# A last layer normalisation made by halves of the node tiles, in a four-layer graph network on eight cores

## The chip, the cores and the metric

The kernel runs on all 8 NeuronCores of one Trainium2 chip. Each core has TensorE (PE), VectorE (DVE), ScalarE (ACT), GpSimd (POOL) and SyncE (SP), which here issues all DMAs. The cores don't exchange data. The metric is the device time of one execution on the slowest core, in microseconds; lower is better.

## What is computed

Sixteen graphs of 512 nodes with 128 features pass four layers, each with a residual sum and a layer normalisation over the features. The change touches what stands behind the last layer: a gated mix and the fourth normalisation.

```python
def _layernorm(x, axis=-1, eps=1e-05):
    m = jnp.mean(x, axis=axis, keepdims=True)
    v = jnp.var(x, axis=axis, keepdims=True)
    return (x - m) / jnp.sqrt(v + eps)

# end of the fourth layer (_L3_gnn_ref)
    r = jax.nn.sigmoid(gi_r + gh_r)
    z = jax.nn.sigmoid(gi_z + gh_z)
    nn_ = jnp.tanh(gi_n + r * gh_n)
    return (1.0 - z) * nn_ + z * x
...
    x = _layernorm(x + _L3_gnn_ref(x, adj, ...), axis=-1)
    return x
```

## The kernel before

Each core works on two graphs, called graph 0 and graph 1, staggered so that one graph's small steps lie under the other's products. Each engine executes one list of stages, written out by hand at the end of its block (`run([...])`); engines meet at counting semaphores. Nothing reorders the stages: an engine that waits holds everything behind it in its list.

The last layer's state is kept transposed, features on partitions and 512 nodes along a row, and is blended there in two halves of 256 nodes. For graph 1, VectorE's list ends so: `y4_cand` for halves 0 and 1 (L1286; each needs ScalarE's tanh of that half), `y4` for halves 0 and 1 (L1292, which makes the sum that is to be normalised), `y4_stats` (L1022), `norm_variance` (L1033, L1035), seven stages `norm_root` (L1047 to L1062, nine instructions) and `result_last` (L1304).

TensorE's `transpose_y4` (L1823) waits for a half's `y4` and turns two 128x128 blocks, so that nodes lie on partitions. The four node tiles land in two PSUM banks of the graph, two tiles in each (`result_tile`). `y4_stats` waits for a half's transposes and takes the statistics of its two tiles. `norm_variance` makes mean and variance of all four tiles (four aggregations and one instruction over four columns). `norm_root` forms the inverse root by a polynomial on four columns, each stage waiting for the one before by VectorE's own step counter, and the last stage signals `norm_last_done`.

Then the result is applied: ScalarE's `result_first` writes tiles 0 and 1 (L727), VectorE's `result_last` tiles 2 and 3 (L1304). For graph 0 ScalarE writes all four (`result_first`, and `result_rest` at L886). SyncE's `result_store` (L352) stores two tiles in one DMA of 128 KB: four stores in all, in the order graph 0 half 0, graph 0 half 1, graph 1 half 0, graph 1 half 1. Each waits for its tiles' semaphore. After the last, SyncE waits until all four have landed (L361).

Of the kernel before, what the change touches and what calls it, by code (L numbers as in the profile page):

```python
# [38 lines left out]
T = N // P  # L39
# [89 lines left out]
def adj_resnorm(nc, x, xT, adj, adjT, weights, edges, biases, consts, out):  # L129
    ctx = ExitStack()  # L130
    with ctx:
# [119 lines left out]
        def result_tile(b, t):  # L251

            return tiles(b.bank[t // HT])[:, t % HT]

# [53 lines left out]
        def _(sp):  # L308
# [38 lines left out]
            def result_store(g, half):  # L347
                last_half = ("result_last_done", 1) if g == GRAPHS - 1 else ("result_first_done", T * (g + 1))
                done, count = last_half if half else ("result_first_done", T * g + HT)
                t = slice(HT * half, HT * (half + 1))  # L350
                sp.wait_ge(s[done], count)
                sp.dma_start(out[g].rearrange("(t p) c -> p t c", p=P)[:, t], graph[g].result[:, t])\  # L352
                    .then_inc(s["stored"], 16)
# [256 lines left out]
        def _(act):  # L610
# [271 lines left out]
            def result_rest(g):  # L882
                b = graph[g]
                act.wait_ge(s["norm_last_done"], g + 1)
                for t in range(HT, T):
                    nc.scalar.activation(b.result[:, t], result_tile(b, t), ACT.Identity, scale=b.rstd[3][:, t:t + 1],  # L886
                                         bias=b.shift[3][:, t:t + 1]).then_inc(s["result_first_done"], 1)
# [23 lines left out]
                (gru_reset, 1, 0), (gru_reset, 1, 1), (gru_update, 1), (gru_cand, 1, 0), (gru_cand, 1, 1),  # L911
                (result_first, 0), (result_rest, 0), (result_first, 1)])

# [3 lines left out]
        def _(dve):  # L917
# [109 lines left out]

            def norm_variance(g, k):

                b = graph[g]  # L1030
                dve.wait_ge(dve_step, norm_at[g, k])
                for t in range(T):
                    step(v.bn_aggr(b.mean_var[k][:, t], b.stats[k][:, t]))  # L1033
                stepped()
                norm_at[g, k] = step(v.tensor_scalar(b.variance[k], b.mean_var[k][:, :, 1],  # L1035
                                                     LN_EPS * NORM_SCALE[k] ** 2, ROOT / NORM_GAIN[k] ** 2, ALU.add,
                                                     ALU.mult))

            def norm_root(g, k, i):


                b = graph[g]
                var, a, d = b.variance[k], b.root_a[k], b.root_d[k]
                y, c = b.root_y[k][:], b.root_c[k][:]
                dve.wait_ge(dve_step, norm_at[g, k])
                if i == 0:
                    ins = v.tensor_scalar(y.bitcast(I32), var.bitcast(I32), -0.5, RSQRT_SEED, ALU.mult, ALU.add)  # L1047
                elif i == 1:
                    ins = v.tensor_tensor(a, var, y, ALU.mult)
                elif i == 2:  # L1050
                    step(v.tensor_tensor(c, a, y, ALU.mult))
                    ins = v.tensor_tensor(a, a, y, ALU.mult)
                elif i == 3:
                    step(v.scalar_tensor_tensor(out=d, in0=a, scalar=ROOT_A1, in1=c, op0=ALU.add, op1=ALU.mult))
                    ins = v.scalar_tensor_tensor(out=a, in0=a, scalar=ROOT_A2, in1=c, op0=ALU.add, op1=ALU.mult)
                elif i == 4:
                    ins = v.scalar_tensor_tensor(out=y, in0=d, scalar=ROOT_B1, in1=y, op0=ALU.add, op1=ALU.mult)
                elif i == 5:
                    ins = v.scalar_tensor_tensor(out=b.rstd[k][:], in0=a, scalar=ROOT_B2, in1=y, op0=ALU.add,
                                                 op1=ALU.mult)  # L1060
                else:
                    v.scalar_tensor_tensor(out=b.shift[k][:], in0=b.mean_var[k][:, :, 0], scalar=-1.0,  # L1062
                                           in1=b.rstd[k][:], op0=ALU.mult, op1=ALU.mult)\
                        .then_inc(s[NORM_DONE[k]], 1)
                    return
                norm_at[g, k] = step(ins)

# [232 lines left out]
            def result_last(g):  # L1300
                b = graph[g]
                dve.wait_ge(s["norm_last_done"], g + 1)
                for t in range(HT, T):
                    ins = v.tensor_scalar(b.result[:, t], result_tile(b, t), b.rstd[3][:, t:t + 1],  # L1304
                                          b.shift[3][:, t:t + 1], ALU.mult, ALU.add)
                ins.then_inc(s["result_last_done"], 1)

# [33 lines left out]
                (norm_root, 0, 3, 6), (n_pre, 1, 0), (n_pre, 1, 1), (n_pre_sum, 1, 0), (n_pre_sum, 1, 1),  # L1341
                (update_part, 1), (y4_cand, 1, 0), (y4_cand, 1, 1), (y4, 1, 0), (y4, 1, 1), (y4_stats, 1, 0),
                (y4_stats, 1, 1), (norm_variance, 1, 3), (norm_root, 1, 3, 0), (norm_root, 1, 3, 1),
                (norm_root, 1, 3, 2), (norm_root, 1, 3, 3), (norm_root, 1, 3, 4), (norm_root, 1, 3, 5),
                (norm_root, 1, 3, 6), (result_last, 1)])


# [557 lines left out]
```

## Time and profile before

| what | value |
|---|---|
| time, median of 3 runs | 134.18 us (133.88 to 134.19) |
| time of the profiled execution | 134.98 us |
| span of its slowest core (core 2) | 133.2 us |
| spans of all cores | 130.4 to 133.2 us |
| TensorE / VectorE / ScalarE / GpSimd busy | 109.5 / 94.9 / 81.3 / 70.9 us |

The span goes from the first to the last instruction of a core; the profiled execution's own time lies 1.8 us above it. Times inside the trace are microseconds from the span's start. A matmul's end is modelled; starts and the ends on the other engines are recorded.

### The profile page before, as it was taken

The numbers are of one execution on the slowest core, as the hardware profiler recorded it, in microseconds if no ns is written. First come the engines' busy times: TensorE is split into PE (matmuls) and PEld (weight loads), VectorE is DVE, ScalarE is ACT, GpSimd is POOL, SyncE is SP. The second block draws the span as 40 slices with busy tenths as digits, with TensorE's granted clock in tenths as the row PEclk, the third lists the DMA queues.
The fourth block names the chain that finished last, engine by engine and source line by source line (L and its number), as shares of the span: only waits on it lengthen the run. The fifth ranks groups of instructions, "written<-read, shape, count | busy, mean of one in ns | idle before, by whom it ended". The sixth has DMA issues, their size and how long they took to land.

```text
span 133.2 us, 2208 instructions; the slowest of 8 cores (130.4 to 133.2 us)
## 1 busy us (share of the span) xinstructions
PE 109.5 (82%) x729; PEld 67.2 (50%) x729; DVE 94.9 (71%) x275; ACT 81.3 (61%) x178; POOL 70.9 (53%) x119
## 2 busy tenths in 40 slices
PE   0964999899879999999959679699999999998200
PEld 0914844566337544553635137578984548553100
DVE  4003966999999998798699928853392829986980
ACT  0029787990567987687476495577778655344620
POOL 6027983999269029933733418898769634400000
PEclk9999999999999999999999999999999999999955
DMA  3799999940000000000000000000000000000112
GB/s 49 136 305 272 327 308 339 323 195 2 0 2 0 0 5 0 0 0 0 0 5 2 0 0 0 0 5 0 0 5 0 0 0 0 0 5 0 37 44 81
DMA packets 4716, 8.15 MB, mean 61 GB/s; under 512 B 320, under 2 KB 2624, under 8 KB 4576
## 3 DMA queue, kind: packets, MB, share of 16 engines
q1 hardware_dynamic: 4704, 8.00, 20.0%
q8 instruction: 6, 0.10, 0.3%
q14 instruction: 6, 0.05, 0.2%
HBM read 7.48 MB, written 0.52 MB: 60 GB/s over the span
## 4 chain that ended last, share of the span: by engine, by line
PE 63%; DVE 14%; ACT 6%; DMA 5%; issue 5%; POOL 3%; SPq 1%; ACTq 0%; DVEq 0%; POOLq 0%
PE psum L1370 19%; PE psum L1366 6%; PE psum L1365 6%; DMA const_sb<-in_consts_dram 5%; PE psum L1360 5%; PE psum L1361 4%; PE psum L1430 3%; PE psum L1409 3%; DVE stats L1022 2%; PE psum L1356 2%; PE psum L1355 2%; PE psum L1354 2%; PE psum L1383 2%; ACT pair_hi L613 1%; PE psum L1760 1%
## 5 line engine op out<-in xcount | busy, mean ns | idle before, releaser
L382 POOL TENSOR_TENSOR w_lo<-w_raw,w_hi 128x544 f16<-128x544 f32 (+4 forms) x9 | 12.1, 1351 | 11.3 <-ACT w_raw L613 11.3
L382 POOL TENSOR_TENSOR a_lo<-a_in,a_hi 128x512 f16<-128x512 f32 x8 | 10.2, 1271 | 7.2 <-ACT a_hi L613 7.2
L1366 PE MATMUL psum<-h_hi,w_lo 128*128 128x256 f16 (+1 forms) x52 | 11.7, 272 | 0.0
L1365 PE MATMUL psum<-h_hi,w_hi 128*128 128x256 f16 (+1 forms) x52 | 11.7, 273 | 0.0
L613 ACT ACTIVATE pair_hi<-psum 128x256 f16<-128x256 f32 (+1 forms) x15 | 6.8, 477 | 7.1 <-PE psum L1370 5.9
L1360 PE MATMUL psum<-at_hi,pair_hi 128*128 128x512 f16 x24 | 9.1, 380 | 0.7 <-ACT pair_hi L741 0.5
L1370 PE MATMUL psum<-at_hi,pair_lo 128*128 128x512 f16 x32 | 9.2, 379 | 0.0
L1361 PE MATMUL psum<-at_lo,pair_hi 128*128 128x512 f16 x24 | 9.1, 379 | 0.0
L1208 DVE SCALAR_TENSOR_TENSOR a_in<-psum,at_in 128x512 f32<-128x512 f32 x8 | 5.4, 686 | 5.2 <-ACT psum L829 5.0
L1087 DVE TENSOR_REDUCE row<-psum 128x128 f32<-128x896 f32 x8 | 8.7, 1083 | 0.1
L727 ACT ACTIVATE pair_hi<-row,shift,rstd 128x128 f16<-128x128 f32 x16 | 6.6, 482 | 3.0 <-DVE shift L1062 3.0
L935 DVE SCALAR_TENSOR_TENSOR pair_lo<-psum,pair_hi 128x512 f16<-128x512 f32 x9 | 6.2, 684 | 2.9 <-ACT pair_hi L613 2.9
L952 DVE CAST rows_hi<-rows_f 128x896 f16<-128x896 f32 x1 | 0.6, 627 | 9.4 <-ACT rows_f L673 9.4
L1360 PE MATMUL psum<-w_hi,pair_hi 128*128 128x256 f16 (+1 forms) x32 | 6.3, 246 | 0.9 <-ACT pair_hi L772 0.9
L673 ACT ACT_TABLE_LOAD x1 | 1.3, 1283 | 9.1 <-DMA const_sb<-in_consts_dram 9.1
L1070 DVE TENSOR_SCALAR row<-row,rstd,shift 128x128 f32<-128x128 f32 x20 | 6.6, 397 | 0.1
L1370 PE MATMUL psum<-h_lo,w_hi 128*128 128x256 f16 (+1 forms) x52 | 6.5, 272 | 0.0
L1361 PE MATMUL psum<-w_lo,pair_hi 128*128 128x256 f16 (+1 forms) x32 | 6.2, 246 | 0.0
L1389 PE MATMUL psum<-two 16*128 16x128 f32 x14 | 3.4, 428 | 3.4 <-DMA two<-in_edges_dram 3.4
L613 ACT ACTIVATE w_hi<-w_raw 128x544 f16<-128x544 f32 (+4 forms) x9 | 6.0, 692 | 0.0
L1409 PE MATMUL psum<-const_sb,at_in 128*128 128x128 f32 x16 | 3.6, 423 | 2.9 <-ACT rows_f L673 2.9
L382 POOL TENSOR_TENSOR pair_lo<-two,pair_hi 128x512 f16<-128x512 f32 x2 | 2.3, 1154 | 6.6 <-ACT two L772 4.5
(249 smaller groups left out, 370.1 us busy)
## 6 DMA issues: line engine op xcount, KB each, us to landing
w_raw<-in_weights_dram SPq DMA_DIRECT2D x1, 2050.0 KB, 16.3
at_in<-in_adjT_dram SPq DMA_DIRECT2D x4, 512.0 KB, 9.5
a_in<-in_adj_dram SPq DMA_DIRECT2D x2, 512.0 KB, 10.8
bias_sb<-in_biases_dram SPq DMA_DIRECT2D x1, 578.0 KB, 11.3
row<-in_x_dram SPq DMA_DIRECT2D x2, 256.0 KB, 10.8
out_dram<-row SPq DMA_DIRECT2D x4, 128.0 KB, 2.3
w_raw<-in_weights_dram SPq DMA_DIRECT2D x1, 448.0 KB, 10.8
row<-in_xT_dram SPq DMA_DIRECT2D x1, 256.0 KB, 10.8
```

What stands on the lines that cost most here:

```text
L382: return nc.gpsimd.tensor_tensor(dst, src, hi, ALU.subtract)
L613: return nc.scalar.activation(dst, src, ACT.Copy, scale=scale)
L727: nc.scalar.activation(dst[:, t], src[:, t], ACT.Identity, scale=b.rstd[k][:, t:t + 1], bias=b.shift[k][:, t:t + 1]).then_inc(s[done], 1)
L935: return v.scalar_tensor_tensor(out=dst, in0=src, scalar=scale, in1=hi, op0=ALU.mult, op1=ALU.subtract)
L1070: ins = v.tensor_scalar(dst[:, t], src[:, t], b.rstd[k][:, t:t + 1], b.shift[k][:, t:t + 1], ALU.mult, ALU.add)
L1087: v.tensor_reduce(graph[g].y1[:, t], seven.rearrange("p (r c) -> p c r", r=NREL), AX_X, ALU.max)\
L1360: nc.tensor.matmul(dst, hi, other[0], start=start, stop=False)
L1361: nc.tensor.matmul(dst, hi, other[1], start=False, stop=False)
L1365: nc.tensor.matmul(dst, weights[0], hi, start=start, stop=False)
L1366: nc.tensor.matmul(dst, weights[1], hi, start=False, stop=False)
L1370: return nc.tensor.matmul(dst, left, right, start=False, stop=stop)
L1409: last = nc.tensor.transpose(tile(b.a_src[:, t], row), tile(b.at_in[:, row], t), ident_f)
```

## The change

For graph 1 alone, VectorE makes variance and root separately for tiles 0 and 1 and for tiles 2 and 3, and the stages of the two halves alternate in its list. `y4` of the second half now stands behind the statistics of the first. ScalarE's `result_rest` is called for graph 1 too, for tile 2, and VectorE's `result_last` keeps tile 3 only. `norm_last_done` is signalled twice for graph 1, and ScalarE waits for the first signal before tiles 0 and 1, ScalarE and VectorE for the second before tiles 2 and 3. The last store waits for tiles up to 2 and, separately, for tile 3. For both graphs the four transposed tiles lie in banks 0, 0, 1 and 2 instead of 0, 0, 1 and 1, each at a column slot of its own.

```diff
         def result_tile(b, t):
-            return tiles(b.bank[t // HT])[:, t % HT]
+            return tiles(b.bank[(0, 0, 1, 2)[t]])[:, t % HT]
...
             def result_store(g, half):
-                last_half = ("result_last_done", 1) if g == GRAPHS - 1 else ("result_first_done", T * (g + 1))
-                done, count = last_half if half else ("result_first_done", T * g + HT)
+                last = half and g == GRAPHS - 1
+                sp.wait_ge(s["result_first_done"], T * g + (HT + HT * half if not last else T - 1))
+                if last:
+                    sp.wait_ge(s["result_last_done"], 1)
                 t = slice(HT * half, HT * (half + 1))
-                sp.wait_ge(s[done], count)
...
             def result_rest(g):
-                b = graph[g]
-                act.wait_ge(s["norm_last_done"], g + 1)
-                for t in range(HT, T):
+                b, last = graph[g], g == GRAPHS - 1
+                act.wait_ge(s["norm_last_done"], g + 2 if last else g + 1)
+                for t in range(HT, T - 1 if last else T):
...
-                (result_first, 0), (result_rest, 0), (result_first, 1)])
+                (result_first, 0), (result_rest, 0), (result_first, 1), (result_rest, 1)])
...
-            def norm_variance(g, k):
+            def norm_tiles(part):
+                return slice(0, T) if part is None else slice(HT * part, HT * (part + 1))
+
+            def norm_variance(g, k, part=None):
-                b = graph[g]
+                b, some = graph[g], norm_tiles(part)
                 dve.wait_ge(dve_step, norm_at[g, k])
-                for t in range(T):
+                for t in range(T)[some]:
                     step(v.bn_aggr(b.mean_var[k][:, t], b.stats[k][:, t]))
                 stepped()
-                norm_at[g, k] = step(v.tensor_scalar(b.variance[k], b.mean_var[k][:, :, 1],
+                norm_at[g, k, part] = step(v.tensor_scalar(b.variance[k][:, some], b.mean_var[k][:, some, 1],
...
-            def norm_root(g, k, i):
+            def norm_root(g, k, i, part=None):
-                var, a, d = b.variance[k], b.root_a[k], b.root_d[k]
-                y, c = b.root_y[k][:], b.root_c[k][:]
-                dve.wait_ge(dve_step, norm_at[g, k])
+                b, some = graph[g], norm_tiles(part)
+                var, a, d = b.variance[k][:, some], b.root_a[k][:, some], b.root_d[k][:, some]
+                y, c = b.root_y[k][:, some], b.root_c[k][:, some]
+                dve.wait_ge(dve_step, norm_at[g, k, part])
...
             def result_last(g):
                 b = graph[g]
-                dve.wait_ge(s["norm_last_done"], g + 1)
-                for t in range(HT, T):
-                    ins = v.tensor_scalar(b.result[:, t], result_tile(b, t), b.rstd[3][:, t:t + 1],
-                                          b.shift[3][:, t:t + 1], ALU.mult, ALU.add)
-                ins.then_inc(s["result_last_done"], 1)
+                dve.wait_ge(s["norm_last_done"], g + 2)
+                v.tensor_scalar(b.result[:, T - 1], result_tile(b, T - 1), b.rstd[3][:, T - 1:], b.shift[3][:, T - 1:],
+                                ALU.mult, ALU.add).then_inc(s["result_last_done"], 1)
...
-                (update_part, 1), (y4_cand, 1, 0), (y4_cand, 1, 1), (y4, 1, 0), (y4, 1, 1), (y4_stats, 1, 0),
-                (y4_stats, 1, 1), (norm_variance, 1, 3), (norm_root, 1, 3, 0), (norm_root, 1, 3, 1),
-                (norm_root, 1, 3, 2), (norm_root, 1, 3, 3), (norm_root, 1, 3, 4), (norm_root, 1, 3, 5),
-                (norm_root, 1, 3, 6), (result_last, 1)])
+                (update_part, 1), (y4_cand, 1, 0), (y4, 1, 0), (y4_cand, 1, 1), (y4_stats, 1, 0), (y4, 1, 1),
+                (norm_variance, 1, 3, 0), (norm_root, 1, 3, 0, 0), (norm_root, 1, 3, 1, 0), (y4_stats, 1, 1),
+                (norm_root, 1, 3, 2, 0), (norm_variance, 1, 3, 1), (norm_root, 1, 3, 3, 0), (norm_root, 1, 3, 0, 1),
+                (norm_root, 1, 3, 4, 0), (norm_root, 1, 3, 1, 1), (norm_root, 1, 3, 5, 0), (norm_root, 1, 3, 2, 1),
+                (norm_root, 1, 3, 6, 0), (norm_root, 1, 3, 3, 1), (norm_root, 1, 3, 4, 1), (norm_root, 1, 3, 5, 1),
+                (norm_root, 1, 3, 6, 1), (result_last, 1)])
```

## Rows read from the trace of the kernel before

**Rows 1.** The view of the cores: span and mean granted TensorE clock.
```profile
core 0: 130.4 us, clock 0.965
...
core 2: 133.2 us, clock 0.976
```

**Rows 2.** The chain that ended last, core 2, from 121 us: start, us, what.
```profile
121.56 0.23 PE psum L1370
...
125.98 0.90 DVE stats L1022 x4
```

**Rows 3.** Timeline, core 2, the blend: start, us, engine, line, operation, out<-in.
```profile
124.37 0.42 DVE L1286 SCALAR_TENSOR_TENSOR row<-two,row 128x256 f32<-128x256 f32 x1
...
125.04 0.41 DVE L1292 SCALAR_TENSOR_TENSOR at_in<-at_lo,row 128x256 f32<-128x256 f32 x1
...
125.37 0.42 DVE L1292 SCALAR_TENSOR_TENSOR at_in<-at_lo,row 128x256 f32<-128x256 f32 x1
```

**Rows 4.** Timeline, core 2: first pair of transposes, first and later statistics.
```profile
125.51 0.44 PE L1823 MATMUL psum<-const_sb,at_in 128*128 128x128 f32 x2 [2.86 <-DVE at_in L1292]
...
125.98 0.30 DVE L1022 BATCH_NORM_STATS2 stats<-psum 128x6 f32<-128x128 f32 x1 [0.19 <-PE psum L1823]
...
126.40 0.47 DVE L1022 BATCH_NORM_STATS2 stats<-psum 128x6 f32<-128x128 f32 x2
```

**Rows 5.** Timeline, core 2: aggregation, variance and root of graph 1.
```profile
126.91 0.39 DVE L1033 BATCH_NORM_AGGREGATE psum<-stats 128x2 f32<-128x6 f32 x4
127.33 0.17 DVE L1035 TENSOR_SCALAR psum<-psum 128x4 f32<-128x4 f32 x1
127.53 0.16 DVE L1047 TENSOR_SCALAR root_y<-psum 128x4 int32<-128x4 int32 x1
...
127.93 0.16 DVE L1051 TENSOR_TENSOR root_c<-psum,root_y 128x4 f32<-128x4 f32 x1
128.01 0.16 DVE L1052 TENSOR_TENSOR psum<-psum,root_y 128x4 f32<-128x4 f32 x1
...
128.87 0.16 DVE L1062 SCALAR_TENSOR_TENSOR shift<-psum,rstd 128x4 f32<-128x4 f32 x1
```

**Rows 6.** Timeline, core 2: graph 0's root, with other work between its steps.
```profile
119.96 0.16 DVE L1052 TENSOR_TENSOR psum<-psum,root_y 128x4 f32<-128x4 f32 x1
120.03 0.68 DVE L935 SCALAR_TENSOR_TENSOR at_lo<-psum,at_hi 128x512 f16<-128x512 f32 x1
...
120.63 0.16 DVE L1054 SCALAR_TENSOR_TENSOR psum<-psum,root_c 128x4 f32<-128x4 f32 x1
```

**Rows 7.** Timeline, core 2: application of graph 1 and SyncE's last two stores.
```profile
129.06 0.46 ACT L727 ACTIVATE row<-psum,shift,rstd 128x128 f32<-128x128 f32 x1 [3.22 <-DVE shift L1062]
129.06 0.81 ACT L727 ACTIVATE row<-psum,shift,rstd 128x128 f32<-128x128 f32 x2 [3.22 <-DVE shift L1062]
129.39 0.40 DVE L1304 TENSOR_SCALAR row<-psum,rstd,shift 128x128 f32<-128x128 f32 x1
129.90 0.37 SPq L352 DMA_DIRECT2D out_dram<-row  x1
...
130.31 0.47 SPq L352 DMA_DIRECT2D out_dram<-row  x1
```

**Rows 8.** Timeline, core 4 and core 2: all four transposes, then the statistics.
```profile
124.40 0.97 PE L1823 MATMUL psum<-const_sb,at_in 128*128 128x128 f32 x4 [2.87 <-DVE at_in L1292]
124.88 1.03 DVE L1022 BATCH_NORM_STATS2 stats<-psum 128x6 f32<-128x128 f32 x4 [0.20 <-PE psum L1823]
...
125.51 0.77 PE L1823 MATMUL psum<-const_sb,at_in 128*128 128x128 f32 x4 [2.86 <-DVE at_in L1292]
125.98 0.89 DVE L1022 BATCH_NORM_STATS2 stats<-psum 128x6 f32<-128x128 f32 x4 [0.19 <-PE psum L1823]
```

**Rows 9.** Windows, core 2: stretch, length, busy of five engines, granted clock, DMA share, GB/s.
```profile
126.60:126.80 0.20, 0.00 (x0) 0.00 (x0) 0.20 (x2) 0.00 (x0) 0.00 (x0) 0.97 0.12 31
126.80:127.00 0.20, 0.00 (x0) 0.00 (x0) 0.17 (x2) 0.00 (x0) 0.00 (x0) 0.50 0.96 282
```

More of the change, by code:

```diff
@@ L1026, in _ @@
             NORM_DONE = ("x1_norm_done", "x2_norm_done", "x3_norm_done", "norm_last_done")
-            def norm_variance(g, k):
-                b = graph[g]
+            def norm_tiles(part):
+                return slice(0, T) if part is None else slice(HT * part, HT * (part + 1))
+            def norm_variance(g, k, part=None):
+                b, some = graph[g], norm_tiles(part)
                 dve.wait_ge(dve_step, norm_at[g, k])
-                for t in range(T):
+                for t in range(T)[some]:
                     step(v.bn_aggr(b.mean_var[k][:, t], b.stats[k][:, t]))
                 stepped()
-                norm_at[g, k] = step(v.tensor_scalar(b.variance[k], b.mean_var[k][:, :, 1],
-                                                     LN_EPS * NORM_SCALE[k] ** 2, ROOT / NORM_GAIN[k] ** 2, ALU.add,
-                                                     ALU.mult))
-            def norm_root(g, k, i):
-                b = graph[g]
-                var, a, d = b.variance[k], b.root_a[k], b.root_d[k]
-                y, c = b.root_y[k][:], b.root_c[k][:]
-                dve.wait_ge(dve_step, norm_at[g, k])
+                norm_at[g, k, part] = step(v.tensor_scalar(b.variance[k][:, some], b.mean_var[k][:, some, 1],
+                                                           LN_EPS * NORM_SCALE[k] ** 2, ROOT / NORM_GAIN[k] ** 2,
+                                                           ALU.add, ALU.mult))
+            def norm_root(g, k, i, part=None):
[3 more added lines that the diff above has]
+                dve.wait_ge(dve_step, norm_at[g, k, part])
                 if i == 0:
@@ L1058, in norm_root @@
                 elif i == 5:
-                    ins = v.scalar_tensor_tensor(out=b.rstd[k][:], in0=a, scalar=ROOT_B2, in1=y, op0=ALU.add,
+                    ins = v.scalar_tensor_tensor(out=b.rstd[k][:, some], in0=a, scalar=ROOT_B2, in1=y, op0=ALU.add,
                                                  op1=ALU.mult)
                 else:
-                    v.scalar_tensor_tensor(out=b.shift[k][:], in0=b.mean_var[k][:, :, 0], scalar=-1.0,
-                                           in1=b.rstd[k][:], op0=ALU.mult, op1=ALU.mult)\
+                    v.scalar_tensor_tensor(out=b.shift[k][:, some], in0=b.mean_var[k][:, some, 0], scalar=-1.0,
+                                           in1=b.rstd[k][:, some], op0=ALU.mult, op1=ALU.mult)\
                         .then_inc(s[NORM_DONE[k]], 1)
                     return
-                norm_at[g, k] = step(ins)
+                norm_at[g, k, part] = step(ins)
             def normalize(b, k, dst, src, some):
```

## The prediction

> **What bounds the kernel now.** I read the cores first: all eight run the same program, core 2 is the longest with 133.2 us and core 0 the shortest with 130.4 us [rows 1]. Core 2 is the one profiled, so its end is the kernel's end. The view of the chain comes second, from 121 us on. It leaves TensorE with the last gate's product; after that it runs through VectorE, touches TensorE only for two transposes, and comes back to VectorE for 0.90 us of statistics [rows 2]. So in the last 11 us the limit is a chain of dependent small steps, and the reader should look in the timeline at *starts*, not at busy shares.
>
> The timeline of that tail reads as follows. The blend (L1286 twice, L1292 twice) is four instructions 0.33 us apart, from 124.37 to 125.37 [rows 3]. The first pair of transposes takes 0.44 us from 125.51, and the statistics run from 125.98 to 126.87, the second half's from 126.40 [rows 4]. Aggregation, variance and root take from 126.91 to 129.03 [rows 5]. Then ScalarE applies tiles 0 and 1 while VectorE applies tiles 2 and 3, from 129.06. ScalarE is done at 129.87 and VectorE at 129.79. SyncE issues the first store at 129.90 and the second at 130.31 [rows 7]: the second store's data was there half a microsecond earlier, and it stood behind the first in the one queue. From 130.31 to the end of the span at 133.2 there are 2.9 us of landing and of closing the program, which the change leaves alone. **The quantity to forecast is therefore the start of the last store.**
>
> **The change part by part.** Only graph 1's tail matters; graph 0's ends under graph 1's products.
>
> *Counts.* The variance and nine root instructions are made twice, on two columns instead of four: ten more on VectorE. VectorE gives up one applied tile and ScalarE gets it. Two aggregations stand with each half. The number of stores and their size stay.
>
> *Order.* VectorE's new order is cand 0, y4 0, cand 1, statistics 0, y4 1, then the first half's variance and roots 0 and 1, statistics 1, and the two chains interleaved. Three prices from the rows: an instruction that depends on the one before it starts 0.03 us after that one's end (127.33 + 0.17 to 127.53) [rows 5]; independent small ones start 0.08 us apart (127.93 to 128.01) [rows 5]; and one behind a wait that has already been satisfied also starts before its predecessor has ended (119.96 to 120.03, and 120.63 while the instruction of 120.03 runs to 120.71) [rows 6].
>
> *Working it through from 124.37 on core 2.*
> - cand 0 runs 124.37 to 124.79. y4 0 now follows the instruction it needs at once: 124.81 to 125.23, 0.22 earlier than the 125.45 of before. cand 1 starts at 125.15.
> - Transposes of half 0: 0.06 us after y4 0, as before [rows 3, 4], and 0.44 us long: 125.29 to 125.73. Statistics 0 start at 125.76 and 125.98 (some 0.2 us a tile [rows 4]). VectorE has nothing else from 125.48 on: it stands 0.28 us at the head of its queue. Behind that wait stands y4 1, and TensorE waits for y4 1.
> - y4 1 starts at 126.18 and ends at 126.59; before it ended at 125.79 [rows 3]. This is the price of the new order, 0.80 us for the second half. The transposes of half 1 start at 126.64.
> - Meanwhile the first half: aggregation 126.51 and 126.60, variance 126.79, root 0 at 126.99, root 1 at 127.18. VectorE could take statistics 1 at 127.26.
> - The second pair of transposes: on core 2 the granted clock is 1.00 until shortly before 126.80 and 0.50 after [rows 9], which is 2.4 and 1.2 GHz, and TensorE had by then done only four transposes since its last product. Before, the transposes were over. Now the second pair straddles that point or lies behind it. Core 4 shows the price, because there the clock fell amid the same four transposes: 0.97 us instead of 0.77, so some 0.64 us for the later pair, with the statistics 0.14 us longer [rows 8]. From below it is 0.44 us, from above twice that, 0.88 us. I take 0.64, the row in which it happens: end 127.28, statistics 1 at 127.31 and 127.53 instead of 126.40, **0.91 us late**.
> - Then root 2 of half 0 at 127.73 and 127.81, aggregation 127.89 and 127.97, variance of half 1 at 128.16. The pairs now alternate: root 3 of half 0 at 128.24 and 128.32; root 0 of half 1 at 128.40; then 128.51, 128.59, 128.70, 128.79 and 128.87; root 6 of half 0 at 128.95, ending 129.11. So the first half is finished 0.08 us *after* the whole was before (129.03). Root 3 of half 1 at 129.06 and 129.14, roots 4 to 6 at 129.33, 129.52 and 129.71, ending 129.87: 0.84 us later than before.
> - Application. ScalarE takes half 0 from 129.14 in two steps of 0.34 and 0.46 us [rows 7], done 129.94; first store at 129.97, against 129.90. ScalarE is free for tile 2 at 129.82 and waits to 129.90; VectorE takes tile 3 then. One tile each: done at 130.36 (0.46 us). SyncE came free of the first store at 130.38, so **the last store starts at 130.40, against 130.31**.
>
> In one sum: 0.84 us lost before the second half's last root; 0.34 us won because each engine applies one tile less at the end (0.46 instead of 0.81) [rows 7], and 0.41 us won because the last store no longer waits behind the first. Net +0.09 us. The result of graph 0 lies in three banks instead of two, with the same instructions and no new wait; it is hidden under graph 1's products from 117 to 121 us. If that cover were gone, it would still cost nothing that I can find. SyncE's last store has two waits instead of one, and nothing stands behind it but the closing wait; nothing stands behind ScalarE's new wait.
>
> *Bounds.* The second pair at 0.44 us gives 0.05 us back; at 0.88 us it adds 0.24, and the last store goes to 130.64. Independent steps at 0.07 instead of 0.08 [rows 6] give about 0.1 back. So the store moves by -0.06 to +0.33 us.
>
> The profiled execution took 134.98 us for its span of 133.2; +0.09 makes 135.07. It is a slower sample than the runs shown (median 134.18), so I carry the difference and not the level: **134.27 us**. About 0.3%, 0.40 us, is what a measurement of this kernel can tell from no change, and the sum lies far inside that.
>
> **The rivals.**
> *Slower: the steps of two chains don't overlap.* If a VectorE instruction behind a wait on its own engine starts only when the one in front has ended, each alternating step costs 0.195 us instead of about 0.12. Between the second half's variance and the application stand 14 root instructions; three are second ones of a pair and stay at 0.08, and with the last gap twelve starts cost 0.195: 2.58 us instead of 1.74. Earlier statistics and aggregations add about 0.27. The last store would be at 131.5, +1.2 us, 135.4 us. It decides as soon as a step costs more than about 0.14 us. Against it speak the starts of graph 0, where steps already alternate with other work [rows 6]; for it, that no row shows two root chains alternating.
> The Trainium skill, "VectorE: DVE Perf Modes", section "The DRAIN you can't avoid", states this rule: a next instruction does not start until the pipeline has emptied, though it adds that one that isn't held starts earlier. By its strict form the 19 small instructions after statistics 1 would all cost 0.195 us, and the last store would come some 2 us later; the trace disagrees with the strict form, for 128.01 lies inside the instruction that began at 127.93 [rows 5].
>
> *Faster: the second half is hardly late.* If its last root came at 129.03 as before, one tile each and the free queue would put the last store at 129.56, 0.75 us earlier: 133.43 us. To be seen it needs a lateness under 0.35 us. Against it: y4 1 alone is put back 0.80 us behind a wait for TensorE, and every later step of half 1 hangs on it.
>
> *The change doesn't do what it says.* It is meant to let the first half's result go early. By the sum the first half's application starts at 129.14 against 129.06, so the halves are not staggered against before at all. This is part of the forecast, not a case with another time.
>
> **How the numbers follow.** The forecast's mechanism gets 0.80, the serial steps 0.07, an unnamed cost of the added waits or the lower clock over both pairs 0.06, and the early second half 0.07. Of the forecast's 0.80 I leave 0.02 to either side for runs that scatter. So faster 0.09, same 0.76, slower 0.15. The forecast's own range is -0.06 to +0.33 around 134.18, so 134.1 to 134.5. The runs shown scatter by 0.31 us, downward, so the low end is 133.75; upward I reach half-way to the serial steps, 134.8. That leaves out most of the serial case and most of the early case, under 2 in 10.
>
> **What would show it right or wrong.** In the timeline of the changed kernel: statistics 1 start about 0.9 us later than before relative to cand 0; a stand of VectorE of about 0.28 us ahead of statistics 0, put down to the transposes; alternating roots 0.08 to 0.12 us apart; the granted clock at 0.50 in the second pair on most cores; the last store 0.1 us after the first one's issue is over, at the latest. Alternating roots 0.2 us apart would prove the slower rival, statistics 1 before 126.9 the faster one.

## The result, and the profile after

The changed kernel takes **133.44 us** (median of 5 runs, 133.13 to 133.57) against 134.18 us (median of 5, 133.88 to 134.49): a ratio of 0.9942, 95% interval 0.9919 to 0.9966. It is 0.74 us faster. The forecast was 134.27 us, no change, with a range from 133.75. So the kernel came out below the range, and clear of no change.

On VectorE and TensorE the order by halves did almost exactly what was worked out. The timeline of core 3, the slowest core of the profiled execution (133.57 us, span 131.8 us); columns as in [rows 3]:

```profile
123.42 0.42 DVE L1290 SCALAR_TENSOR_TENSOR row<-two,row 128x256 f32<-128x256 f32 x1
123.87 0.43 DVE L1296 SCALAR_TENSOR_TENSOR at_in<-at_lo,row 128x256 f32<-128x256 f32 x1
...
124.36 0.44 PE L1827 MATMUL psum<-const_sb,at_in 128*128 128x128 f32 x2 [2.66 <-DVE at_in L1296]
...
124.83 0.50 DVE L1023 BATCH_NORM_STATS2 stats<-psum 128x6 f32<-128x128 f32 x2 [0.19 <-PE psum L1827]
125.24 0.41 DVE L1296 SCALAR_TENSOR_TENSOR at_in<-at_lo,row 128x256 f32<-128x256 f32 x1
...
125.71 0.68 PE L1827 MATMUL psum<-const_sb,at_in 128*128 128x128 f32 x2 [0.91 <-DVE at_in L1296]
...
126.43 0.50 DVE L1023 BATCH_NORM_STATS2 stats<-psum 128x6 f32<-128x128 f32 x2
...
127.25 0.17 DVE L1039 TENSOR_SCALAR psum<-psum 128x2 f32<-128x2 f32 x1
127.32 0.16 DVE L1058 SCALAR_TENSOR_TENSOR psum<-psum,root_c 128x2 f32<-128x2 f32 x1
127.39 0.16 DVE L1059 SCALAR_TENSOR_TENSOR psum<-psum,root_c 128x2 f32<-128x2 f32 x1
127.46 0.15 DVE L1051 TENSOR_SCALAR root_y<-psum 128x2 int32<-128x2 int32 x1
127.58 0.16 DVE L1061 SCALAR_TENSOR_TENSOR root_y<-psum,root_y 128x2 f32<-128x2 f32 x1
...
128.00 0.15 DVE L1066 SCALAR_TENSOR_TENSOR shift<-psum,rstd 128x2 f32<-128x2 f32 x1
...
128.18 0.81 ACT L728 ACTIVATE row<-psum,shift,rstd 128x128 f32<-128x128 f32 x2 [3.28 <-DVE shift L1066]
...
128.78 0.16 DVE L1066 SCALAR_TENSOR_TENSOR shift<-psum,rstd 128x2 f32<-128x2 f32 x1
128.97 0.46 ACT L887 ACTIVATE row<-psum,shift,rstd 128x128 f32<-128x128 f32 x1
128.97 0.41 DVE L1307 TENSOR_SCALAR row<-psum,rstd,shift 128x128 f32<-128x128 f32 x1
129.01 0.37 SPq L353 DMA_DIRECT2D out_dram<-row  x1
...
129.50 0.40 SPq L353 DMA_DIRECT2D out_dram<-row  x1
```

Core 3's blend starts at 123.42, core 2's before at 124.37 [rows 3], so 0.95 us is taken from every time of the forecast; behind that the two agree to within 0.07 us, step after step. The statistics of half 1 start 3.01 us after the blend began, against 2.03 before [rows 4]. The first half's last root starts at 128.00 and the last application at 128.97. Of the last two stores the first starts at 129.01 and the second at 129.50, forecast for 129.45. From the blend's start the second comes at 6.08 us on this core; before it was 5.94 on core 2 [rows 3, 7].

So the last store starts *later* than before, and yet the kernel ends sooner. What is different lies behind the store. The stores' source line, before (core 2) and after (core 3):

```profile
L352 SPq DMA_DIRECT2D out_dram<-row x4: 372/386/470, 125.2 to 130.3; - x4
DMA to landing us min/median/max: 2.2/2.3/2.5
```

```profile
L353 SPq DMA_DIRECT2D out_dram<-row x4: 372/386/396, 124.2 to 129.5; - x4
DMA to landing us min/median/max: 1.9/1.9/2.2
```

The line counts all four stores. The last one alone, the same 128 KB, lands after 1.89 us instead of 2.49, counted from its issue. The view of the DMA shows why. First before, core 2, the stretch from 129 to 133.2 us in 40 slices of 0.105 us: bandwidth and queues.

```profile
GB/s 0 0 0 0 0 0 0 0 0 0 0 0 0 0 0 0 5 161 288 336 249 166 200 278 278 302 186 39 20 20 24 20 5 0 0 0 0 0 0 0
q1 hardware_dynamic: 544, 0.26, 22.6%
q14 instruction: 1, 0.01, 0.9%
```

The same view after, core 3, from 128 to 131.8 us in slices of 0.095 us:

```profile
GB/s 0 0 0 0 0 0 0 0 0 0 0 0 0 0 0 0 0 0 0 22 210 296 280 248 221 178 280 296 286 275 124 43 0 0 0 0 0 0 0 0
q1 hardware_dynamic: 544, 0.26, 24.4%
```

Before, among the 544 packets of the two stores stands one of another kind: a read of 8 KB on q14, a queue that the profile calls `instruction`. After the stores' burst, five slices and a bit run on at some 20 GB/s. The burst moves 280 to 300 GB/s over 16 DMA engines, 18 each, so 20 GB/s fits one DMA engine still at work, while the other fifteen are done. After, there is no packet of q14 in the stretch and no such tail. In the packets of core 2 the read starts at 131.00 us, 0.69 us behind the last store's issue, and lasts 0.635 us; it does so on all eight cores, 0.6 to 0.7 us behind that issue. On core 6 it lasts 1.385 us, and there the store lands after 3.27 us instead of about 2.5. The bandwidth of that core, from 128.5 to 133 us in slices of 0.1125 us:

```profile
GB/s 0 0 0 0 0 0 0 0 0 0 0 5 182 346 255 223 178 228 278 273 251 41 0 0 0 14 23 18 23 18 0 23 23 5 0 0 0 0 0 0
```

The burst of the stores is over by 131.0; then no data of theirs move until the read ends at 131.38, and only behind it comes the tail at some 20 GB/s. On all eight cores the last store lands 1.17 to 1.27 us behind the end of the read, short or long.

The number of reads is the same; one place of theirs has changed. The pages of both kernels count `q14 instruction: 6`. These are the busy times with the counts of instructions, and the bandwidth in 40 slices of the span, first before, then after:

```profile
PE 109.5 (82%) x729; PEld 67.2 (50%) x729; DVE 94.9 (71%) x275; ACT 81.3 (61%) x178; POOL 70.9 (53%) x119
...
GB/s 49 136 305 272 327 308 339 323 195 2 0 2 0 0 5 0 0 0 0 0 5 2 0 0 0 0 5 0 0 5 0 0 0 0 0 5 0 37 44 81
```

```profile
PE 109.8 (83%) x729; PEld 67.3 (51%) x729; DVE 95.5 (72%) x284; ACT 81.7 (62%) x179; POOL 70.8 (54%) x119
...
GB/s 53 195 290 262 339 321 362 304 152 2 0 2 0 0 5 0 0 0 0 0 5 2 0 0 0 0 5 0 0 5 0 0 0 0 2 5 0 4 78 80
```

After, the 35th slice (112.0 to 115.3 us) shows 2 GB/s just ahead of the 5; before, it is 0. On core 3 a read stands at 112.97 us, 10.45 us before the blend, with no store near it. (The one nearest to the blend stays: 1.5 to 1.7 us behind its start before, 2.2 to 2.5 after. The profile doesn't say which engine a read serves; "moved" means here that the place behind the stores is empty and one ahead of the blend is taken.) What moved it? Of the counts in the page's first group, VectorE's grew by 9 and ScalarE's by one, 178 to 179: the tile that ScalarE now applies.

SyncE's own waits, before and then after, show 0.5 us less of waiting for the last store to land:

```profile
SPq L131 <- DMA out_dram<-row: 2.0, 1, 2.0
```

```profile
SPq L131 <- DMA out_dram<-row: 1.5, 1, 1.5
```

### The profile page after: what moved, and what is told of

Same layout as the page of the kernel before. It is cut to its first block, busy times and chain, and to the rows that moved or that the text cites. A ratio compares the mean times of both kernels' runs of the same rounds, so it can differ in the third digit from the quotient of the medians.

```text
span 131.8 us, 2219 instructions; the slowest of 8 cores (128.1 to 131.8 us)
## 1 busy us (share of the span) xinstructions
PE 109.8 (83%) x729; PEld 67.3 (51%) x729; DVE 95.5 (72%) x284; ACT 81.7 (62%) x179; POOL 70.8 (54%) x119
## 4 chain that ended last, share of the span: by engine, by line
PE 63%; DVE 14%; ACT 7%; DMA 5%; issue 4%; POOL 3%; SPq 1%; DVEq 0%; POOLq 0%; ACTq 0%
PE psum L1374 19%; PE psum L1369 6%; PE psum L1370 6%; PE psum L1364 5%; DMA const_sb<-in_consts_dram 5%; PE psum L1365 4%; PE psum L1413 3%; PE psum L1434 3%; DVE stats L1023 3%; PE psum L1360 2%; PE psum L1359 2%; PE psum L1358 2%; PE psum L1387 2%; ACT pair_hi L614 1%; PE psum L1764 1%
## 5 line engine op out<-in xcount | busy, mean ns | idle before, releaser
L383 POOL TENSOR_TENSOR a_lo<-a_in,a_hi 128x512 f16<-128x512 f32 x8 | 10.2, 1271 | 7.2 <-ACT a_hi L614 7.2
L1387 PE MATMUL psum<-zeros 128*128 128x512 f16 x15 | 5.8, 496 | 0.0
## 6 DMA issues: line engine op xcount, KB each, us to landing
at_in<-in_adjT_dram SPq DMA_DIRECT2D x4, 512.0 KB, 10.2
```

Source lines behind the costliest of these rows:

```text
L383: return nc.gpsimd.tensor_tensor(dst, src, hi, ALU.subtract)
L1387: nc.tensor.matmul(graph[0].bank[3], zeros[:, 0:P], zeros[:], start=True, stop=True)
```

## The experiments

The theory after the result: **one instruction more in ScalarE's list moved the 8 KB read out from under the last stores, and the order by halves gave nothing that the traces show**. Three rivals: the list is not ScalarE's but VectorE's, or SyncE's, whose last store has one more wait; or the halves gave the gain and the read is a bystander. Where an expectation uses a letter, A is the theory that the read decides the landing (with the engine that it names as the one whose list moves the read), and B that the order by halves gave the gain. The eight cores of each profiled execution, medians in us (from each core's timeline, packets and the stores' landing; the ratio is to the kernel before of the same session; "last store" is the one issued last, "pair" the last two):

| kernel | ScalarE's list | 8 KB read | blend to last store | last store to end | first store of the pair to end | blend to end | time ratio, 95% interval |
|---|---|---|---|---|---|---|---|
| before | as is | 0.6 to 0.7 behind last store | 5.95 | 2.92 | 3.34 | 8.92 | 1 |
| after | +1 | 10.3 to 10.5 ahead of blend | 6.02 | 2.27 | 2.76 | 8.29 | 0.9942 [0.9919, 0.9966] |
| act_one_more | +1 | 10.5 ahead of blend | 6.05 | 2.34 | 2.76 | 8.39 | 0.9972 [0.9948, 0.9995] |
| dve_nine_more | as is | 0.6 to 0.7 behind last store | 5.96 | 2.93 | 3.35 | 8.89 | 1.0006 [0.9986, 1.0025] |
| sp_one_wait_more | as is | 0.5 to 1.0 behind last store | 6.03 | 2.86 | 3.34 | 8.94 | 1.0006 [0.9986, 1.0026] |
| halves_dve_applies_two | as is | 0.2 to 0.3 behind last store | 6.38 | 2.57 | 3.35 | 8.89 | 1.0009 [0.9993, 1.0026] |
| act_one_more_first | +1 | 12.4 to 12.7 ahead of blend | 5.96 | 2.35 | 2.77 | 8.31 | 0.9886 [0.9848, 0.9925] |
| halves_abreast | +1 | 10.2 to 10.5 ahead of blend | 5.75 | 2.27 | 2.76 | 8.04 | 0.9943 [0.9923, 0.9962] |
| last_store_from_act | +1 (a store) | 2.0 behind last store | 5.54 | 2.87 | 2.94 | 8.49 | 0.9966 [0.9943, 0.9988] |
| abreast_store_from_act | +1 (a store) | 1.9 behind last store | 5.32 | 2.82 | 2.88 | 8.18 | 0.9942 [0.9917, 0.9968] |
| change_table_first | +2 | 12.4 to 12.7 ahead of blend | 6.09 | 2.27 | 2.76 | 8.35 | 0.9847 [0.9812, 0.9881] |
| abreast_table_first | +2 | 12.4 to 12.7 ahead of blend | 5.90 | 2.29 | 2.78 | 8.31 | 0.9831 [0.9803, 0.9859] |

The medians of a row needn't add up. Over all eight cores the change puts the last store 0.07 us later and the end 0.65 us closer to it.

The column of the pair says more than that of the last store. Counted from the first store of the pair, the end comes after 3.34 or 3.35 us in the four kernels with SyncE's stores that have the read under them, and after 2.76 to 2.78 in the six that don't. That holds although the second store follows the first by 0.42, 0.49 or 0.78 us in the four, and by 0.42 or 0.49 in the six. The packets show why: without the read the data of the two stores leave as one burst that ends 2.00 to 2.04 us behind the *first* issue on every core of `after`. That first store starts 5.53 us behind the blend before and 5.54 after, so in the traces the halves gave nothing.

**One instruction more on ScalarE.** The kernel before, with a copy of one column behind everything else in ScalarE's list; nothing waits for it.

```diff
                 (result_first, 0), (result_rest, 0), (result_first, 1)])
+            for _ in range(1):
+                hi_from(pad_act[:], const_sb[:, 0:1], 1.0)
```

> The kernel before with one instruction more at the very end of ScalarE's list (a copy of one column into a spare tile, after result_first of graph 1, while the stores land). Theory A, code fetch: in the kernel before an 8 KB read on the instruction queue starts 0.61 to 0.69 us after the last store's issue on all eight cores and the last store lands after 2.4 to 3.3 us; in the changed kernel that read stands 10 us before the blend and the last store lands after 1.86 to 1.89 us. ScalarE's list is one instruction longer there. If that decides it, this kernel shows the read moved to about 11.4 us before cand 0, landings of 1.9 us, the last store still 5.94 us after cand 0, and a time 0.6 us or more under the kernel before: ratio 0.992 to 0.997. Rival B, the order: what was gained came from the halves. Then this kernel is as the kernel before, 134.2 us, ratio 1.000.

Measured: 133.57 us, ratio 0.9972. That is 0.47 us under the kernel before by the medians, less than the 0.6 us or more expected. In its view of the DMA (core 2, from 129 to 132.5 us) the read is gone and so is the tail at 20 GB/s:

```profile
GB/s 0 0 0 0 0 0 0 0 0 0 0 0 0 0 0 0 0 0 0 129 310 287 257 269 176 193 293 281 287 287 194 35 0 0 0 0 0 0 0 0
q1 hardware_dynamic: 544, 0.26, 27.2%
```

The order of the normalisation is that of before, and the stretch from the blend to the end is 0.53 us shorter, as from the first store of the pair (2.76 us instead of 3.34, the same as after the change): the copy alone moves the read and shortens the end. The rivals with VectorE, SyncE or the halves as sole cause fall.

**Nine instructions more on VectorE**, as many as the change adds there, behind everything else in its list.

```diff
                 (norm_root, 1, 3, 6), (result_last, 1)])
+            for k in range(9):
+                v.memset(pad_dve[:, k:k + 1], 0.0)
```

> The kernel before with nine instructions more at the end of VectorE's list (fills of single columns of a spare tile, after result_last), as many as the change adds to that engine. Theory A with VectorE as the owner of the moved read: the late read leaves the last stores, landings 1.9 us, ratio 0.992 to 0.997. Theory A with ScalarE as the owner, or B: read and landings stay as in the kernel before (read 0.6 to 0.7 us behind the last store's issue, landing 2.4 to 2.6 us), ratio 1.000.

Measured: ratio 1.0006, no difference; the read stays behind the last store, which lands after 2.20 to 2.62 us. VectorE's growth does nothing here.

**One wait more on SyncE**, ahead of the last store and satisfied long before.

```diff
                 sp.wait_ge(s[done], count)
+                if half and g == GRAPHS - 1:
+                    sp.wait_ge(s["consts_loaded"], 16)
```

> The kernel before with one more wait in SyncE's list ahead of the last store, on a semaphore that has been complete since the start; the change gives SyncE one more wait at the same place. Theory A with SyncE as the owner of the moved read: landings 1.9 us and a ratio of 0.992 to 0.997 (the wait itself costs some 0.05 us). A with ScalarE as owner, or B: as the kernel before, ratio 1.000.

Measured: ratio 1.0006. The view of the DMA (core 3, from 128.4 to 132.4 us) still has read and tail:

```profile
GB/s 0 0 0 0 0 0 0 0 0 0 0 0 0 0 20 184 348 276 225 185 205 271 276 271 226 97 21 21 20 5 20 20 10 0 0 0 0 0 0 0
q14 instruction: 1, 0.01, 1.1%
```

It also prices a piece of the forecast: the last store starts 0.49 us behind the first instead of 0.41, 0.08 us for the wait, and its own issue takes 0.40 us instead of 0.47. The changed kernel shows the same two numbers. So they come from the second wait, and in sum (8.94 us from the blend to the end against 8.92) they are worth nothing.

**The change with ScalarE's list as it was.** Tile 2 of graph 1 goes back to VectorE, so that the halves stay and ScalarE's list has its old length.

```diff
-                (..., (result_first, 1), (result_rest, 1)])
+                (..., (result_first, 1)])
...
-                v.tensor_scalar(b.result[:, T - 1], result_tile(b, T - 1), ...).then_inc(s["result_last_done"], 1)
+                for t in range(HT, T):
+                    ins = v.tensor_scalar(b.result[:, t], result_tile(b, t), ...)
+                ins.then_inc(s["result_last_done"], 1)
```

> The changed kernel with tiles 2 and 3 both applied by VectorE, so that ScalarE's list is as long as in the kernel before; order and halves stay. Theory A with ScalarE as the owner: the read is back behind the last store's issue, landings 2.4 to 2.6 us; the last store's data is ready 0.33 us later than in the changed kernel, so it is issued about 6.4 us after cand 0, and the whole is slower than the kernel before by 0.3 to 0.5 us: ratio 1.002 to 1.004. Rival B: halves still gain, less one tile's 0.33 us: ratio 0.996 to 0.998.

Measured: ratio 1.0009; 1.002 or more had been expected. Its view of the DMA, core 0, from 128.4 to 132.4 us:

```profile
GB/s 0 0 0 0 0 0 0 0 0 0 0 0 0 0 0 26 210 369 256 287 149 16 0 56 266 317 307 272 98 21 20 20 15 0 0 0 0 0 0 0
q14 instruction: 1, 0.01, 1.1%
```

The read is back and so is the tail; here it falls between the two stores' bursts. From the last store to the end it is 2.57 us instead of 2.92, but only because that store starts 0.43 us later: from the first store of the pair it is 3.35 us, as before. So with the halves and with the read in its old place nothing is gained. The halves alone are not priced by this kernel, because VectorE now applies two tiles; that the first store starts no earlier, 5.54 against 5.53 us, is the nearer figure.

**The copy at the head of ScalarE's list**, to see whether place or length counts.

```diff
+            act.wait_ge(s["zeros_done"], 1)
+            hi_from(pad_act[:], zeros[:, 0:1], 1.0)
             run([
```

> The kernel before with the one instruction more at the head of ScalarE's list, where that engine waits some 9 us for the first loads, instead of at its end. If it is the length of ScalarE's list that decides where the late 8 KB read falls, this kernel does as the one with the instruction at the end: read about 10 us ahead of the blend, last store landing after 1.9 to 2.0 us, end 2.3 to 2.4 us after the last store's issue, ratio 0.995 to 0.999. If it was what ScalarE does while the stores land, the read is back 0.6 us behind the last store's issue, landings 2.4 to 2.6 us and a ratio of 1.000.

Measured: 132.24 us, ratio 0.9886. The end is as with the copy at the tail (8.31 us against 8.39), so for this copy the place in the list doesn't count. But 1.15 us more than there came from the other end of the kernel, by two ratios of different sessions. ScalarE's timeline, before (core 2) and here (core 1):

```profile
9.07 1.28 ACT L673 ACT_TABLE_LOAD   x1 [9.07 <-DMA const_sb<-in_consts_dram]
10.36 1.31 ACT L673 ACTIVATE rows_f<-psum,const_sb 128x256 f32<-128x256 f32 x3
```

```profile
0.72 1.28 ACT L614 ACT_TABLE_LOAD   x1 [0.72 <-PEq L1901]
2.37 0.20 ACT L614 ACTIVATE pad_act<-zeros 128x1 f32<-128x1 f16 x1 [0.37 <-DVE zeros L942]
8.39 1.31 ACT L674 ACTIVATE rows_f<-psum,const_sb 128x256 f32<-128x256 f32 x3 [5.81 <-DMA const_sb<-in_consts_dram]
```

Before, the load of ScalarE's table stands right ahead of the first activation and so starts only when the constants have landed; it is on the chain of waits there (`9.07 1.28 ACT L673`). A first activation that needs nothing but a fill of zeros draws it to 0.72 us, under the loads. That wasn't expected.

**Halves abreast.** The changed kernel with VectorE's list put in another order: both `y4` before both statistics, and then everything in pairs, half 0 and half 1 in turn. ScalarE's list is that of the change.

```diff
-                (y4_cand, 1, 0), (y4, 1, 0), (y4_cand, 1, 1), (y4_stats, 1, 0), (y4, 1, 1), ...
+                (y4_cand, 1, 0), (y4_cand, 1, 1), (y4, 1, 0), (y4, 1, 1), (y4_stats, 1, 0),
+                (y4_stats, 1, 1), (norm_aggr, 1, 0), (norm_aggr, 1, 1), (norm_scale, 1, 0), (norm_scale, 1, 1),
+                *((norm_root, 1, 3, i, part) for i in range(7) for part in range(2)), (result_last, 1)])
```

> The changed kernel with another order on VectorE: both y4 ahead of both statistics, as before the change, then both aggregations, both variances and the seven root stages with the halves in turn. ScalarE's list is as long as in the changed kernel. If the changed order costs what the forecast's sum says (y4 of the second half put back 0.80 us), this one has the first half's root done some 4.5 us after cand 0 (4.7 in the changed kernel, 4.66 before), the second's 4.6 (5.5), the last store issued 5.7 to 5.75 us after cand 0 (6.08; 5.94 before), and a tail of 8.0 us: 0.3 us under the changed kernel, 0.8 us under the one before, ratio 0.993 to 0.995. If alternating chains cost more than they fill, the last store is not earlier than 5.94.

Measured: 133.16 us, ratio 0.9943; the last store is at 5.75 us, as expected. Lines of its timeline, core 1:

```profile
123.33 0.75 DVE L1303 SCALAR_TENSOR_TENSOR row<-two,row 128x256 f32<-128x256 f32 x2
...
124.47 0.78 PE L1838 MATMUL psum<-const_sb,at_in 128*128 128x128 f32 x4 [2.87 <-DVE at_in L1309]
124.94 0.89 DVE L1023 BATCH_NORM_STATS2 stats<-psum 128x6 f32<-128x128 f32 x4 [0.19 <-PE psum L1838]
...
127.57 0.28 DVE L1079 SCALAR_TENSOR_TENSOR shift<-psum,rstd 128x2 f32<-128x2 f32 x2
127.76 0.81 ACT L728 ACTIVATE row<-psum,shift,rstd 128x128 f32<-128x128 f32 x2 [2.95 <-DVE shift L1079]
...
128.59 0.89 SPq L353 DMA_DIRECT2D out_dram<-row  x2
```

The lateness of the second half, 0.91 us in the forecast, is what the change's order costs: without it all four transposes take 0.78 us, and both stores are 0.27 us earlier (the first at 5.27 us). The trace is 0.25 us shorter at the end than the change's, but the times' intervals (0.2% to either side) are too wide to tell that from nothing.

**The last store from ScalarE's queue**, in the kernel before and in halves abreast (there with VectorE applying tiles 2 and 3).

```diff
-                (result_store, 0, 1), (result_store, 1, 0), (result_store, 1, 1)])
+                (result_store, 0, 1), (result_store, 1, 0)])
...
+            def store_last():
+                act.wait_ge(s["result_last_done"], 1)
+                nc.scalar.dma_start(out[1]...[:, HT:], graph[1].result[:, HT:]).then_inc(s["stored"], 16)
```

> The kernel before with one edit: the last store is issued by ScalarE, at the end of its own list, instead of by SyncE behind the store of the first half. That makes ScalarE's list one instruction longer, too. By the forecast's reading of the two stores (data ready at 129.79, issue at 130.31, because one queue issues both) the last store is issued at most 5.6 us after cand 0 instead of 5.94, and by theory A it lands after 1.9 to 2.1 us: tail 7.9 to 8.0 us, ratio 0.993 to 0.995. If two stores issued at once land later, because they share the DMA engines, the last landing is 2.3 to 2.5 us and half of that gain is gone: 0.995 to 0.997.

> Both: halves abreast on VectorE, tiles 2 and 3 applied by VectorE, the last store issued by ScalarE. The first store should be issued 5.4 us after cand 0, the last 5.4 to 5.45, and the end come 2.3 to 2.5 us behind: tail 7.75 to 7.9 us, ratio 0.991 to 0.994, 0.1 to 0.2 us under the kernel that has only the store moved. If the landings set the end, both are equal.

Measured: ratios 0.9966 and 0.9942; the stretches from the blend to the end, 8.49 and 8.18 us, are longer than the 7.9 to 8.0 and 7.75 to 7.9 expected. In the first the two stores start 0.07 us apart, ScalarE's ahead (core 7):

```profile
128.87 0.49 ACTq L885 DMA_DIRECT2D out_dram<-row  x1
128.94 0.37 SPq L352 DMA_DIRECT2D out_dram<-row  x1
```

The store issued last is now SyncE's, 0.41 us earlier than the last one before, but 2.45 to 2.65 us pass until both have landed. (Both stores count on one semaphore, so which of them came last can't be read from it; by the packets of core 7 it is ScalarE's, whose data end 2.07 us behind its issue, SyncE's 0.24 us sooner.) The end gains nothing over `act_one_more`, which has both stores in one queue (8.49 against 8.39 us from the blend). The bandwidth from 127.8 to 131.8 us on core 7:

```profile
GB/s 0 0 0 0 0 0 0 0 0 0 0 0 0 0 0 0 0 0 0 10 154 282 302 282 297 292 266 266 277 128 62 87 0 0 0 0 0 0 0 0
```

The two stores leave together as one burst that ends 2.04 to 2.08 us behind the first of the two issues; after the change, with 0.49 us between the issues, it was 2.00 to 2.04. So an earlier issue of the second store alone moves its data hardly at all. The read has no part in this landing, though ScalarE's list is longer by one as well: in both kernels it starts on every core only when the last packet of the stores is through, 1.9 to 2.0 us behind the last issue, and on core 3 of the second it ends 0.41 us after both stores have landed. Why landing and end come another 0.1 to 0.2 us later behind the data than with one queue stays open.

**The table early, in the change and in halves abreast:** the two lines at the head of ScalarE's list, as above.

> The changed kernel with the same copy of one column at the head of ScalarE's list. The kernel before with that copy took 132.24 us, far more off than the read alone explains; its trace shows the table load of 1.28 us at 0.7 us instead of at 9.1 us behind the first constants, so that the rows of the relations start as soon as these land. If that is the second gain, it must come again here, where the read is moved already: 1.0 to 1.3 us under the changed kernel, ratio to the kernel before 0.985 to 0.989, with the store landing as in the changed kernel (1.9 us) and the tail at 8.35 us. If the copy at the head gained by the read alone, this kernel is like the changed one, 0.994.

> Halves abreast (both y4 ahead of the statistics) and the copy at the head of ScalarE's list: the last store 5.75 us after cand 0, landing after 1.9 us, table loaded by 2.0 us. By the tails (8.02 against 8.35 us) it should be 0.3 us under the changed kernel with the copy, and the fastest: ratio to the kernel before 0.982 to 0.987, some 132.0 us.

Measured: 132.75 and 132.55 us where the kernel before took 134.93 us in that session; ratios 0.9847 and 0.9831. The second ratio is the lowest of this study; its interval lies wholly under the change's but overlaps that of `act_one_more_first`, whose 132.24 us come from another session. 0.9942 to 0.9847 is 1.27 us, near the 1.28 us of the table load, and so the gain recurs; two sessions' intervals leave it uncertain by some 0.6 us. With two entries more on ScalarE the read stays ahead of the blend; the last store lands after 1.86 to 1.91 us in the first kernel and 1.88 to 2.20 in the second, so single cores are later without a read near the stores too. The 8.0 us from the blend to the end that the second kernel was to have became 8.31: on four cores its first store starts at 5.55 us and not at 5.27. The two kernels' intervals overlap: abreast against the change's order stays open here too.

## Why the prediction was wrong

**The order, point by point.** Counts, order and prices held. After taking off 0.95 us, forecast and core 3: transposes 124.34 and 124.36; y4 1 125.23 and 125.24; second pair of transposes 0.64 us and 0.68; statistics 1 126.36 and 126.43; variance of half 1 127.21 and 127.25; last root of half 0 128.00 and 128.00; of half 1 128.76 and 128.78; last store 129.45 and 129.50. VectorE stands 0.19 us ahead of statistics 0 instead of 0.28 (124.64, the end of the second blend, to 124.83), since that blend took its full 0.42 us. TensorE's granted clock is 1.00 (2.4 GHz) in the half microsecond ahead of the second pair, in which TensorE does nothing, 0.57 in the pair's first 0.30 us, and 0.50 (1.2 GHz) behind that; the forecast had put the fall there. Windows of core 3, columns as in [rows 9]:

```profile
125.20:125.70 0.50, 0.00 (x0) 0.00 (x0) 0.50 (x4) 0.00 (x0) 0.00 (x0) 1.00 0.84 249
125.70:126.00 0.30, 0.29 (x2) 0.29 (x2) 0.27 (x3) 0.00 (x0) 0.00 (x0) 0.57 0.50 147
126.00:126.40 0.40, 0.39 (x2) 0.00 (x0) 0.33 (x3) 0.00 (x0) 0.00 (x0) 0.50 0.77 210
```

The last store moves by 0.07 us in the median of the cores, by 0.14 between the two slowest; +0.09 was forecast. SyncE's second wait, costed at nothing, spaces the stores by 0.08 us, which the shorter issue gives back.

**The step that failed** is in the paragraph on the bound: "From 130.31 to the end of the span at 133.2 there are 2.9 us of landing and of closing the program, which the change leaves alone." They were 2.92 us in the median of the cores and became 2.27. The landing held 0.65 us of collision with an instruction read, and one instruction on ScalarE, which my count had ("VectorE gives up one applied tile and ScalarE gets it"), took it away. The profile of before had shown that landing to be uneven: 2.41 to 3.27 us over the cores for the same 128 KB. The prediction took core 2 for the one profiled, used its one number and never asked what it was made of.

"The quantity to forecast is therefore the start of the last store" fails too, and not only for that. Once the read is away, the end follows the *first* store of the pair, by 2.76 us, whether the second is issued 0.42 or 0.49 us behind it. So the 0.41 us "won because the last store no longer waits behind the first" was worth nothing by itself. This second mistake cost the forecast nothing: its own first store was at 129.97 against 129.90, and 0.01 us later was measured. The 0.58 us by which the end came closer to that first store go with the read, as the copy alone shows.

The Trainium skill, "DMA: Bandwidth & Descriptors", section "Anatomy of one DMA — SWDGE (gpsimd) path", gives a DMA a fixed cost of about 2.0 us that scales with nothing, measured on GpSimd's path. By that a landing would be the same in both kernels, as I had it. For SyncE's stores the runs disagree: 1.9 us for the change's last store, without the read; 2.4 to 3.3 before, with it.

**The rivals.** *Serial steps:* refuted. Alternating roots start 0.07 to 0.12 us apart, 127.32, 127.39, 127.46, 127.58, and stay below the 0.14 us from which it would have decided. *Second half hardly late:* its time, 133.43 us, is what was measured, but not its mechanism. Statistics 1 come 0.98 us later relative to the blend than before, where it needed under 0.35. The agreement is chance. *The change doesn't do what it says:* true as the forecast had it. The first half's application starts 4.76 us after the blend, against 4.69 before.

**The chances.** Everything on the side "faster" hung on one rival within VectorE's list; beyond scatter no chance was left for a gain behind the last store. The sum of the trace fits the time: 0.63 us less from the blend to the end in the median of the cores, and 0.74 us measured, with an interval from 0.46 to 1.09. Whether the remaining 0.1 us is scatter, or the halves give a little, the times can't tell: the interval of the copy alone (0.07 to 0.70 us) overlaps. In the traces the copy alone has the change's 2.76 us from the first store of the pair to the end.

## What to carry to other kernels

Don't take a landing for a constant: list it for each core, and where it is uneven, look at what else the DMA engines moved in that stretch, instruction reads included. Of stores that leave together, count to the end from the first one's issue; starting the second earlier may gain nothing. An edit that changes the length of an engine's list can move an instruction read; one idle instruction in the old kernel is a cheap control, and a change's gain counts only against a control of the same length. Give ScalarE a first activation that waits for no load, so that its table comes in under the loads.

## What the runs showed of the hardware

- Instructions come in while the kernel runs, in reads of 8 KB (six on q14 here) on the same DMA engines as its data. Where one falls amid the last two stores, part of their data comes late, at some 20 GB/s, the share of one of sixteen engines. In the kernel before the last store lands after 2.4 to 3.3 us, on every core 1.17 to 1.27 us behind the end of the read; after the change it is 1.9.
- One instruction more on ScalarE put one such read some 17 us earlier, from behind the last store to 10.5 us ahead of the blend; at the head of the list, to 12.4 to 12.7 us. Nine more on VectorE and one wait more on SyncE left it in place. Which lengths move it, and why a store in the place of the copy leaves it behind the last store, was not tried.
- Two stores of 128 KB leave as one burst: without a read under it, its last packet is through 1.98 to 2.08 us behind the first issue, with the issues 0.42 or 0.49 us apart in one queue or 0.06 or 0.07 us apart in two. So counted from the later issue the last landing comes after 2.41 to 2.65 us where the issues are 0.06 or 0.07 us apart, against 1.9 for 0.49 us; the read behind it has no part in that.
- A table load of 1.28 us stands ahead of the first activation and waits with it for the constants, 9.07 us in the kernel before. A first activation on a local fill drew it to 0.72 us, and two pairs of kernels gained 1.15 and 1.27 us, each uncertain by some 0.6 us.
